# The last layer of a four-layer graph network: counts loaded by transposing DMAs, all row sums kept in PSUM, one sweep of 26 blocks

## What was changed

1. Counts are stored by pairs of destination blocks: node 2l+t of a pair lies at byte 2l+t of a 256-byte row (125 pairs used). A transposing DMA of 2-byte elements loads them turned, so that one partition holds two neighbouring destinations, an even and an odd one. There are 26 blocks of destinations (even or odd nodes of a pair; the last two have 63 and 62 rows). The stage buffers hold a whole pair, 6400 bytes a partition each, and lie in the memory of x3; the builder stores once per pair.
2. TensorE's turns of counts go, and VectorE reads the counts in SBUF, at every second byte. All 25 sums stand in the eight banks (block 0 in two pieces), so there is one sweep, of 26 blocks, and the copies of sums between sweeps go.
3. Scores come from x by folded weights (W a, made early in the kernel), so h3 goes. s3 makes scores in both orders of nodes, hnode multiplies x by W in the order of pairs, and arow comes after hnode.
4. The running maximum has another form; two passes over 3125 elements behind it go.

```diff
-        c_stage = [tile([128, H, P], U8) for _ in range(2)]
+        c_stage = [x3_whole[:, :, :].rearrange("p h d -> p (h d)")[:, k * H * 64:(k + 1) * H * 64].bitcast(U8).rearrange("p (h l) -> p h l", l=CP) for k in range(2)]
-        c_dram = nc.dram_tensor("counts", [H, 128, N], U8, kind="Internal").ap()
+        c_dram = nc.dram_tensor("counts", [GT, 128, H * CP], U8, kind="Internal").ap()
@@ SyncE, builder
-                    for k in range(blocks):
-                        b = p * 2 + k
-                        sp.wait_ge(unit_out, p * UNITS + (UNITS // 2 + 1 if k == 0 and blocks == 2 else units_of(blocks)))
-                        sp.dma_start(xb[qp][k][:], x_in[bass.ds(b * P, P), :]).then_inc(xb_loaded[qp], 16)
-                        sp.dma_start(c_dram[bass.ds(b, 1)]..., c_stage[k]...).then_inc(c_stored[k], 16)
+                    sp.wait_ge(unit_out, p * UNITS + units_of(blocks))
+                    sp.dma_start(c_dram[bass.ds(p, 1)]..., c_stage[qp]...).then_inc(c_stored[qp], 16)
+                    for k in range(blocks):
+                        sp.dma_start(xb[qp][k][:], x_in[bass.ds((p * 2 + k) * P, P), :]).then_inc(xb_loaded[qp], 16)
@@ SyncE, last layer
+                def turned_counts(p, qp, blocks):
+                    if not isinstance(p, int) or p > 1:
+                        sp.wait_ge(c3_used, p - 1)
+                    sp.dma_start_transpose(c3[qp].bitcast(F16),
+                                           c_dram[bass.ds(p, 1)].rearrange("a p f -> p (a f)").bitcast(F16)).then_inc(c3_loaded[qp], 16)
@@ TensorE, early
+            nc.tensor.transpose(acc[:, 7, 0:D], W3[:], ident[:]).then_inc(w3_turned, 1)
+            ...
+            pe.wait_ge(wa_ready, 1)
@@ TensorE, ahead of the sweep
-            linear("h3", [(W3[:], xT)])
             def node_terms(q, c0, cw):
                 for j, b in enumerate(BLOCKS[q]):
-                    last = nc.tensor.matmul(acc[0:P, q, 2 * j:2 * j + 2], hidden[:, 0, b * P:(b + 1) * P], A3[:], ...)
+                    nc.tensor.matmul(acc[0:P, q, 2 * j:2 * j + 2], xT[:, b * P:(b + 1) * P], WA[:], ...)
+                for j, b in enumerate(BLOCKS2[q]):
+                    last = nc.tensor.matmul(acc[0:pair_rows(b), q, 8 + 2 * j:10 + 2 * j], xT[:, pair_nodes(b)], WA[:], ...)
             fill("s3", node_terms)
-            linear("arow", [(A3S[:], hidden[:, 0])])
-            to_nodes("hnode", hidden[:, 0])
+            fill("hnode", pair_features)            # one matmul with W3 for each of the 26 blocks
+            linear("arow", [(WAS[:], xT)])
@@ TensorE, sweep: the turns ("counts") and the three sweeps go
+                def body(p, qp, blocks):
+                    for par in range(2):
+                        ...
+                        for k, order in enumerate((list(range(1, 13)) + [0], list(range(13, H)))):
+                            pe.wait_ge(e3_ready[k], b + 1)
+                            for h in order:
+                                for bank, o, d0, d1 in sum_regions(h):
+                                    last = nc.tensor.matmul(acc[0:P, bank, o:o + d1 - d0], e3[par][0:rows, h, :], hN[...], ...)
@@ ScalarE, builder: two evictions for each unit, where the middle unit of a pair had four
@@ VectorE, sweep: in halves of 13 and 12 source blocks, then all 25
+                def products(p, par, c):
+                    ...
+                        last = nc.vector.scalar_tensor_tensor(out=e3[par][0:rows, HALF[k], :], in0=relu3[par][0:rows, HALF[k], :],
+                                                              scalar=kj[0:rows, b:b + 1], in1=c[0:rows, HALF[k], 0:P, par],
+                                                              op0=ALU.add, op1=ALU.mult)
+                def largest(p, par, c):
+                    ...
+                    last = nc.vector.scalar_tensor_tensor(out=r, in0=c[0:rows, :, 0:P, par], scalar=sp_[0:rows, b:b + 1], in1=r,
+                                                          op0=ALU.min, op1=ALU.max)
@@ VectorE, behind the sweep
-                link(nc.vector.tensor_scalar(urow, smax, 0.5, -BIG, ALU.is_lt, ALU.mult))
-                link(nc.vector.scalar_tensor_tensor(out=smax, in0=smax, scalar=s(15), in1=urow, op0=ALU.mult, op1=ALU.add))
-                link(nc.vector.tensor_tensor_reduce(urow, smax, arow, 1.0, -2.0 * BIG, ALU.add, ALU.max, s(2)))
+                link(nc.vector.tensor_tensor_reduce(scaled_row, smax, scaled_row, 1.0, 0.0, ALU.add, ALU.max, s(2)))
```

More of the change, by code:

```diff
@@ L154, in gnn_stack @@
         at[0] = 0
-        cb = [tile([128, QB, N], U8) for _ in range(2)]
+        cb = [tile([128, 2, H, CP], U8) for _ in range(2)]
         x16 = [tile([P, H, D], F16) for _ in range(2)]
         at[0] = 0
[L161 to L173, removed]
+        NB2 = 2 * GT
+        BLOCKS2 = [list(range(q * QB, min(NB2, (q + 1) * QB))) for q in range(NQ)]
+        HALF = (slice(0, 13), slice(13, H))
+        relu3 = [tile([P, H, P]) for _ in range(2)]
+        hN = tile([P, NB2, D + 2])
+        c3 = [tile([128, H, CP], U8) for _ in range(2)]
+        e3 = [tile([P, H, P]) for _ in range(2)]
+        assert len(BLOCKS2[-1]) == 2
         arow = hidden[0:P, 1, :]
         urow = aggT[0:P, :]
+        scaled_row = normT[0:P, :]
         smax = yT[0:P, :]
+        turned_w3, wide_b3, diag_b3 = normT[:, 0:D], normT[:, D:2 * D], normT[:, 2 * D:3 * D]
         sd = small[0:P, 32:32 + H]
[L178 to L183, removed]
+        sdp = x3[:, 2, 32:32 + NB2]
+        bj = x3[:, 0, 0:NB2]
+        vj = x3[:, 0, 32:32 + NB2]
+        kj = x3[:, 1, 0:NB2]
+        nkj = x3[:, 1, 32:32 + NB2]
+        evj = x3[:, 2, 0:NB2]
+        sp_ = x3[:, 1, 64:64 + NB2]
         at[0] = 0
@@ L257, in gnn_stack @@
         l3_ready = sem("l3_ready")
-        c3_loaded = [sem(f"c3_loaded{k}") for k in range(4)]
-        c3_mm = [sem(f"c3_mm{k}") for k in range(2)]
+        w3_turned = sem("w3_turned")
+        w3_out = sem("w3_out")
+        wa_mm = sem("wa_mm")
+        wa_ready = sem("wa_ready")
+        c3_loaded = [sem(f"c3_loaded{k}") for k in range(2)]
+        c3_used = sem("c3_used")
         e3_ready = [sem(f"e3_ready{k}") for k in range(2)]
-        piece_max = [sem(f"piece_max{k}") for k in range(2)]
+        row_max = sem("row_max")
         relu_ready = sem("relu_ready")
@@ L306, in gnn_stack @@
                   ("back2", both), ("fwd3", both),
-                  ("h3", both), ("s3", dve_all), ("arow", act_all), ("hnode", dve_all),
+                  ("s3", dve_all), ("hnode", dve_all), ("arow", act_all),
                   ("fwd3n", dve_all), ("back4", both)]
@@ L406, in gnn_stack, with pair_nodes, pair_rows, block_rows @@
         assert PAIRS % 2 == 0 and UNITS % 2 == 1 and BATCHES % 2 == 0 and max(n for _, n in batches_of(2)) == KEYMAX
[L408 to L417, removed]
+        def pair_nodes(b):
+            first = b // 2 * GD * P + b % 2
+            return slice(first, min(N, first - b % 2 + GD * P), 2)
+        def pair_rows(b):
+            return len(range(*pair_nodes(b).indices(N)))
+        def block_rows(p, par):
+            return pair_rows(2 * p + par) if last_block(p) else P
+        def sum_regions(h):
+            if h:
+                return [((h - 1) // 3, (h - 1) % 3 * (D + 1), 0, D + 1)]
+            return [(0, 3 * (D + 1), 0, P), (1, 3 * (D + 1), P, D + 1)]
         block = ctx.enter_context(nc.Block())
@@ L475, in _ @@
                 sp.wait_ge(dense_mm, 2 * NQ)
[L476 to L493, removed]
+                def turned_counts(p, qp, blocks):
[3 more added lines that the diff above has]
+                                           c_dram[bass.ds(p, 1)].rearrange("a p f -> p (a f)").bitcast(F16)).then_inc(c3_loaded[qp], 16)
+                for p in range(GT):
+                    turned_counts(p, p % 2, 1 if p == PAIRS else 2)
             with sp.If(fast < 1):
@@ L654, in _ @@
             pe.wait_ge(first_out, NQ)
+            pe.wait_ge(loaded, 16 * len(loads))
+            nc.tensor.transpose(acc[:, 7, 0:D], W3[:], ident[:]).then_inc(w3_turned, 1)
+            pe.wait_ge(w3_out, 1)
+            nc.tensor.matmul(acc[:, 7, 0:2], turned_w3, A3[:], start=True, stop=True)
+            nc.tensor.matmul(acc[:, 7, 2:4], wide_b3, A3[:], start=True, stop=True)
+            nc.tensor.matmul(acc[:, 7, D:2 * D], ones[:], diag_b3, start=True, stop=True).then_inc(wa_mm, 1)
+            pe.wait_ge(wa_ready, 1)
             n = 0
@@ L784, in _ @@
             to_features("fwd3", x)
[L785 removed]
             def node_terms(q, c0, cw):
                 for j, b in enumerate(BLOCKS[q]):
[L789 to L790 removed]
+                    nc.tensor.matmul(acc[0:P, q, 2 * j:2 * j + 2], xT[:, b * P:(b + 1) * P], WA[:], start=True, stop=True)
+                for j, b in enumerate(BLOCKS2[q]):
+                    last = nc.tensor.matmul(acc[0:pair_rows(b), q, 8 + 2 * j:10 + 2 * j], xT[:, pair_nodes(b)], WA[:], start=True, stop=True)
@@ L791, in node_terms, with pair_features @@
```

(132 more changed lines are left out.)

155 lines of the change are left out of this document (72 added, 83 removed).

## The computation

```python
x = _layernorm(x + L0(x, src, dst, edge_weight))     # three layers that aggregate over the edges
x = _layernorm(x + L1(x)); x = _layernorm(x + L2(x))
# last layer
h = x @ W + bias
s_src, s_dst = h @ a[:128], h @ a[128:]
e = leaky_relu(s_src[src] + s_dst[dst], 0.2)
e = exp(e - max(e))
rowsum = segment_sum(e, src, N) + 1e-08
h_prime = segment_sum(e[:, None] * h[dst], src, N) / rowsum[:, None] + x
return _layernorm(x + elu(layernorm(h_prime) * gamma + beta))
```

## The kernel as it stood

| | |
|---|---|
| median of 3 runs | 1048.84 us (1046.88 to 1051.29) |
| profiled execution, its own time | 1046.85 us |
| its span in the trace | 1045.0 us |
| TensorE busy | 840.9 us (80%) |
| VectorE busy | 719.2 us (69%) |
| ScalarE busy | 437.9 us (42%) |
| mean granted TensorE clock | 0.914 |

### One profiled run, no edit

The page is one execution under the profiler, slowest core; times in us unless marked ns, Lnnn a source line. Parts: engine busy times, 40 slices in busy tenths (PEclk is TensorE's granted clock), DMA queues, the critical chain, the costliest instruction groups (busy, mean ns, idle before and its releaser), DMA issues.

```text
span 1045.0 us, 19671 instructions
## 1 busy us (share of the span) xinstructions
PE 840.9 (80%) x7290; PEld 617.5 (59%) x7290; DVE 719.2 (69%) x1256; ACT 437.9 (42%) x783; POOL 25.1 (2%) x27
## 2 busy tenths in 40 slices
PE   2003799999999999996998699997999999999240
PEld 1003777777777777764544444545689888888130
DVE  3939978888888888867301700127599899799983
ACT  1502666666666666652100400112444444444151
POOL 1140100000000000000000000000000000000000
PEclk9556799999999999998999899998899999999755
DMA  3220101000000000005152134000011111111002
GB/s 105 68 67 0 37 20 38 37 36 18 36 36 36 36 36 18 35 23 200 62 182 74 68 123 138 23 0 1 2 44 54 47 45 49 40 50 34 2 1 61
DMA packets 38059, 51.71 MB, mean 49 GB/s; under 512 B 7067, under 2 KB 27387, under 8 KB 37882
## 3 DMA queue, kind: packets, MB, share of 16 engines
q1 hardware_dynamic: 35930, 48.55, 14.3%
q0 software_dynamic: 2080, 2.51, 0.9%
HBM read 39.42 MB, written 11.61 MB: 49 GB/s over the span
## 4 chain that ended last, share of the span: by engine, by line
issue 43%; PE 37%; DVE 13%; ACT 4%; POOL 1%; DMA 1%; ACTq 0%; DVEq 0%; POOLq 0%; SPq 0%
PE acc L691 12%; PE acc L679 7%; PE acc L715 7%; PE acc L628 6%; PE acc L718 3%; DVE hidden L1145 3%; ACT arena L973 2%; DVE stats L1093 1%; POOL arena L521 1%; DVE arena L1237 1%; PE acc L651 1%; DVE x L1466 1%; PE acc L604 1%; PE acc L611 1%; DVE mv L1080 1%
## 5 line engine op out<-in xcount | busy, mean ns | idle before, releaser
L715 PE MATMUL acc<-arena 128*128 128x100 f16 x1563 | 158.7, 216 | 18.8 <-ACT arena L973 9.7
L828 PE MATMUL acc<-arena 125*125 (+1 forms) x1250 | 162.2, 280 | 10.1 <-DVE arena L1438 8.2
L715 PEld LDWEIGHTS acc<-arena 128*128 128x128 f16 x1563 | 134.2, 100 | 43.2 <-issue 17.6
L828 PEld LDWEIGHTS acc<-arena 125*125 125x125 f32 x1250 | 145.0, 187 | 21.3 <-issue 15.4
L718 PE MATMUL acc<-arena 128*128 128x50 f16 x1563 | 152.0, 191 | 0.0
L691 PE MATMUL acc<-arena 125*128 125x500 f32 (+1 forms) x350 | 147.6, 543 | 1.7 <-DMA arena<-in_x 1.2
L718 PEld LDWEIGHTS acc<-arena 128*128 128x128 f16 x1563 | 130.8, 98 | 24.3 <-issue 23.1
L1025 ACT ACTIVATE arena<-aggT,x 125x1000 f32<-125x1000 f32 (+1 forms) x75 | 94.0, 1258 | 97.5 <-DVE arena L1438 97.5
L628 PE MATMUL acc<-arena 125*128 125x500 fp8e4 (+1 forms) x700 | 133.5, 351 | 0.0
L1438 DVE SCALAR_TENSOR_TENSOR arena<-arena,x,acc 125x750 f32<-125x750 f32 (+1 forms) x100 | 102.3, 1023 | 23.3 <-ACT arena L1025 20.7
L1237 DVE TENSOR_TENSOR arena<-arena 128x2560 f16<-128x2560 f16 (+1 forms) x75 | 116.3, 1551 | 0.0
(11 more groups left out here) (200 smaller groups left out, 1015.6 us busy)
## 6 DMA issues: line engine op xcount, KB each, us to landing
arena<-counts SPq DMA_DIRECT2D x12, 1562.5 KB, 6.7
counts<-arena SPq DMA_DIRECT2D x25, 390.6 KB, 2.9
arena<-counts SPq DMA_DIRECT2D x50, 125.0 KB, 2.1
arena<-counts SPq DMA_DIRECT2D x25, 140.6 KB, 2.2
x<-in_x SPq DMA_DIRECT2D x1, 1562.5 KB
arena<-in_x SPq DMA_DIRECT2D x25, 62.5 KB
normT<-inverse_degrees SPq DMA_DIRECT2D x1, 1562.5 KB, 6.7
out_x<-x SPq DMA_DIRECT2D x1, 1562.5 KB
```

Source lines behind the costliest of these rows:

```text
L715: nc.tensor.matmul(acc[:, bank, o:o + GW], lo[:, jj, :, c], kk[:, 0:2, jj, :, c].rearrange("p w (l h) -> p l w h", h=H), start=True, stop= ...
L828: last = nc.tensor.matmul(acc[0:P, a, o * (D + 1):(o + 1) * (D + 1)], e3[ph % 2][:, c:c + P], hN[:, bass.ds(b, 1), 0:D + 1].rearrange("p a ...
```

## Expected

VectorE was taken to bound the three sweeps (212 us of 970.69), with TensorE just under it in the new sweep. Terms 29 + 5 - 7 - 5 - 1 = 21 us saved gave 1028 us, range 1008 to 1050.

## On the chip

Slower: a run takes 1.3% more time than it did.

The changed kernel takes 1061.84 us in the median of 4 runs (1058.18 to 1064.40), the kernel before 1047.86 us beside it (1046.44 to 1051.29). The ratio is 1.0126, with a 95% interval of 1.0086 to 1.0166: slower by 1.3%, where 1028 us was forecast. The profiled execution took 1062.33 us, with a span of 1060.5 us and a mean granted TensorE clock of 0.891.

The account below looks back on a forecast made before the run.

Parts of the forecast that it names:

- one store per pair ahead of the loads of x: In the builder: the store issued before the loads of x may hold up TensorE a little, 1 us lost.
- The entry of the last layer: Ahead of the sweep: s3 at about 11.4 us, more hnode passes and arow last end some 7 us later.
- The end of the sweep: Behind the sweep: the VectorE passes of 1.79 and 3.48 us go, 5 us less.
- The clearing of the buffers: Stage buffers: clearing takes 10.9 us instead of 5.34, the first eviction waits for it, 5 us more.
- The sweep: Last layer: two VectorE passes a block, about 6.96 us, over 26 blocks; 183 us with hand-overs, 29 us less.
- The danger named: Sweep's count loads: if turning made a pair take 20 us, the sweep would last 260 us, the kernel about 1105 us.

## Afterwards

### Why the prediction was wrong

**The main cause: the loads of x stand behind a large store in the builder, a term put at 1 us that cost 25.** The prediction said that one store per pair ahead of the loads of x "may hold up TensorE a little in the builder: 1 us". This is the step that failed: the mechanism was seen, and its size was missed by far. TensorE's products stopped 13 times for the loads of x, 18.8 us in sum, against one stop of 1.2 us before the change, and the builder ended 25.5 us later. With the loads issued ahead of the store, a pair earlier, and nothing else changed, the kernel took 1036.85 us instead of 1061.84, its products waited for x no more, and the last product of the builder started at 478.6 us, as before the change (478.4). So this one term turns the sign: without it the change gains 0.9% (a ratio of 0.991 to the unchanged kernel). The store of 800 KB goes out when the pair's last unit is evicted, the loads follow, and in the trace their packets began only when the store's had ended: they landed 5.1 us after their issue, where the product wanted them after 4.0. In the unchanged kernel the later of a pair's two loads is issued at the same point, but ahead of its store; it landed in 2.35 us, and the product, 4.1 us after the issue, did not wait. The prediction did not work out, from the time of issue and the slot of the first product, how little was left.

The 18.8 us of stops are not the whole of the 25. In the profiled execution four passes behind one of them took 3.21 us instead of 1.94, at a granted clock of 0.57; in the traces of five kernels with these stops that happened in none to five of the 12 pairs, and the last product started at 502.5 us with none and at 513.6 with five. What decides in which pair it happens is open.

**The entry of the last layer (from the first matmul behind the turn of x to the first product), put at 7 us, cost 14.7.** The count of passes was right, the price was not: s3 (the round of the scores) was priced at 0.11 us a pass, which its 50 passes had cost in the unchanged kernel, and its 102 passes of 2 columns took 18.7 us instead of 11.4, since the granted clock fell to 0.50 while they ran. That is 7.3 of the 7.7 us missed. It was not h3's absence ahead of them: with the wide matmuls of another round (arow) put ahead of s3, it still took 17.3 us. With the same matmuls 64 columns wide instead of 2, the clock went to 1.00 and s3 took 11.8 us. The unchanged kernel showed a sign of it: right behind its 50 passes of s3, wide matmuls ran at a mean clock of 0.77.

**The end of the sweep, put at 5 us of gain, lost 3.8.** The two passes did go. But VectorE then waited 9.37 us for the last sums, which took 22.68 us for two blocks instead of 12. Two things made that wait, neither of them foreseen: VectorE did the last pair's maximum ahead of its products, so the sums started late (with the usual order the wait was 3.88 us), and the last two blocks, of 63 and 62 rows, ran at the half clock (with 125 rows as well, each took 5.98 us and VectorE did not wait for them).

**The clearing of the buffers was forecast rightly by itself** (10.80 us for 10.9), and counted as 5 us lost. With the loads of x moved, the first product still came 3.9 us later than in the unchanged kernel, but each pair of the builder then took 28.4 us instead of 28.7, and the builder ended no later. So the loss was made good by a gain that the prediction did not have, and what made it was not isolated.

**The sweep was right, and for the reason given.** Forecast 183 us and 29 us less; measured 182.1 and 30.1 less, with TensorE waiting for VectorE's two passes of 3.6 and 3.5 us a block. The danger named, a transposing DMA that makes a pair take 20 us, did not come: 5.3 us to landing. With the loads moved, arow ahead of s3, and the usual order in the last pair, the kernel took 1025.10 us, 0.9795 of the unchanged one: the change's idea holds, and what it dragged along hid it.

### What to carry to other kernels

When a change merges stores, look at what stands behind them on the same issuing engine: a small load that a matmul needs soon should be issued ahead of a large store, and its slack is read as the time from its issue to the slot of the instruction that waits for it. A stop that repeats is read at several of its places: of the 12 here, the one with the slow passes was the exception. A stage off the change's main idea can cost more than the idea brings, so each moved transfer gets its own line in the sum, with that slack. And a price per pass, taken from a row, holds only at the clock of that row: for thin or short matmuls that grow in number, forecast a second sum at the half clock.

### What the runs showed of the hardware

A TensorE that is busy by the profile's count is not always at the full clock, of its two levels 1.2 and 2.4 GHz. In a round of 102 passes of 2 columns the first eight took 0.93 us; later in it, eight took 1.82 us, and over 12.00 us the engine was busy 12.00 while the granted clock stood at 0.50, the lower level. With 64 columns in their place it went to 1.00. During sums over 63 and 62 rows it was busy 8.00 of 8.00 us at 0.50. The two blocks took 22.68 us, 20.70 with an earlier start, and with that start and 125 rows each took 5.98 us. It is not quite regular: in the kernel with all three moves the first of the two short blocks still took 5.98 us. The Trainium skill, "TensorE: Matmul & The Clock Gate", section "What's actually happening", says that the clock gate follows how busy the engine has been; the trace does not agree where busy is read as the profile counts it.

Two small loads issued right behind a store of 800 KB on the same engine landed 5.07 us after their issue, and their first packet started at 257.27 us, when the store's last ended, at 257.33; one issued ahead of a store started its packets 0.92 us after its issue and landed after 2.35 us.

Reading fp8 counts at every second byte from SBUF, a pass of VectorE over 3125 elements took 3.47 us, as a float32 pass did (3.48 us).
